# Scores of an attention stage in four column tiles of TensorE, and its values copied out of PSUM by ScalarE

## The chip, the cores and the metric

The kernel runs on one core of a Trainium2 chip. The metric is the device time in microseconds (us) of one execution, as the median of several runs. A profile comes from one further execution.

## The reference

A small language-model tower: a convolution over embedded tokens, a gated attention, a mixture of experts, a second attention and a second mixture of experts, each added to the running activations `h` (16 batches, 1,024 tokens, 64 channels). The change concerns the first attention, of 8 heads of 32 channels:

```python
qkv = normed @ W_qkv.T
q, k, v = jnp.split(qkv, 3, axis=-1)
gate = jax.nn.sigmoid(to_heads(x @ W_gate.T + b_gate))
scores = jnp.einsum('bhid,bhjd->bhij', q, k) * D ** (-0.5)
attn = jax.nn.softmax(scores, axis=-1)
out = jnp.einsum('bhij,bhid->bhjd', attn, v) * gate
out = out.transpose(0, 2, 1, 3).reshape(B, N, H * D)
return x + out @ W_final.T + b_final
```

The sum runs over the queries i, so the output of a head is v transposed times attn, and the softmax's sum of each query can be divided out of v instead of attn.

## The kernel before, in words

Stages follow one another: convolution (to about 270 us), the first attention (`emit_attention0`, line 553), the first mixture of experts, the second attention, the last mixture. Each is one block in which every engine runs its own instruction stream over the batches; `turns` (line 601) emits a first part with the preparation of batch 0, then batch 0, then a hardware loop over batches 1 to 14 (its body is one batch, written out, so 14 passes with 13 branches back), then batch 15.

A batch of the first attention has 64 units: 2 groups of 4 heads, 8 tiles of 128 queries, 4 heads. The order of all work is a list of events written by hand (`batch_events`, line 504), which each engine walks in the same order and takes what is its own. For every unit u:

- `score`: TensorE multiplies 128 queries of a head by its 1,024 keys into one slot of `ring`, a ring of three PSUM tiles of 128 x 1,024 in f32. q and k are split in f16 high and low parts and stacked, 96 rows, so one f16 matmul per half of 512 keys gives the score (line 653). VectorE takes the negated maximum per query out of the slot (line 716), ScalarE the exponential with that bias, into `exps`, with its sum (line 766), and frees the slot.
- `av`, eight units later: for one quarter of the keys, four heads, v divided by the sums (`vz`, 128 queries x 32 channels, stationary) times the exponentials (256 columns, f32), each head in its own 32 columns of the array and 32 partitions of `outT` (line 667). Each of these four f32 matmuls is two instructions in the trace.
- every fourth unit `values`: the reciprocal of the sums on VectorE (line 723), the product with v on GpSimd (line 797).

Between the units stand the other ring events, for which a slot of the same ring is taken in turn: in `OWN`, the q, k, v and gate of group 1 of this batch after units 8, 12, 27 and 29; in `PREV`, the projection of the previous batch after 14 and 34; in `NEXT`, the transposed input (xT) of the next batch after 32 and its q, k, v and gate of group 0 after 40, 48, 56 and 58. After unit 8 and 40 VectorE also multiplies a finished `outT` by the gate (line 728). `READER` says which engine reads a slot: ScalarE ("act") for score, q, k and gate, VectorE ("dve") for xT, v and proj. TensorE waits, ahead of writing a slot, for the semaphore of the engine that read it last (`slot_free`), and the reader waits for `item_done` of its own kind. ScalarE's copy of q and k is line 775, its gate line 779; VectorE's copy of v is line 737, its projection's add line 744.

Of the kernel before, what the change touches and what calls it, by code (L numbers as in the profile page):

```python
# [29 lines left out]
P = 128  # L30
# [443 lines left out]

READER = {"score": "act", "q": "act", "k": "act", "gate": "act", "xT": "dve", "v": "dve", "proj": "dve"}

OWN = {8: ("q", 1), 12: ("k", 1), 15: ("high_q", 1), 17: ("low_q", 1), 18: ("high_k", 1), 20: ("low_k", 1),
       27: ("v", 1), 29: ("gate", 1)}  # L480
# [72 lines left out]
def emit_attention0(nc, h_sb, stats, ident, w):  # L553
    mean, r1, r2 = stats[:, 0, :], stats[:, 2, :], stats[:, 3, :]
    schedule = attention_schedule()
    with ExitStack() as ctx:
# [69 lines left out]
        @block.tensor  # L626
        def _(pe):
            slot_free["act"].open(pe)
            out_free.open(pe)
            w.wait(pe)  # L630
            pe.wait_ge(w_scaled.sem, w_scaled.take())

            def body(b, b_next, events):
                unread = 0
                for e in events:
                    if e.kind in READER:
                        tile = ring[e.slot]
                        if e.kind == "score" and e.n % (TILES * HG) == 0:
                            stack = stacked[e.group]
                            pe.wait_ge(stack.sem, stack.take(STACK_DMAS * 16))  # L640
                        if e.kind == "xT":
                            pe.wait_ge(staged.sem, staged.take())
                        if e.kind == "proj" and e.final:
                            pe.wait_ge(out_free.sem, out_free.take())
                        free = slot_free[e.slot_reader]
                        unread += (READER[e.kind] == "dve") - (e.slot_reader == "dve")
                        pe.wait_ge(free.sem, free.take())
                        if e.kind == "q" and e.n == 0 and unread:
                            xT_read = slot_free["dve"]
                            pe.wait_ge(xT_read.sem, xT_read.taken + unread)  # L650
                    if e.kind == "score":
                        for j in range(2):
                            last = nc.tensor.matmul(tile[:, j * HALF:(j + 1) * HALF],  # L653
                                                    q_st[e.group][:, e.head, e.tile * P:(e.tile + 1) * P],
                                                    k_st[e.group][:, e.head, j * HALF:(j + 1) * HALF],
                                                    start=True, stop=True)
                        last.then_inc(score_done.sem, 1)
                    elif e.kind == "av":
                        c, first = e.quarter, e.n % TILES == 0
                        if c == 0:  # L660
                            pe.wait_ge(vz_done.sem, vz_done.take())
                        if c == 0 and first:
                            pe.wait_ge(out_free.sem, out_free.take())
                        quarter = slice(c * T // 4, (c + 1) * T // 4)
                        for h in range(HG):

                            last = nc.tensor.matmul(outT[h * DH:(h + 1) * DH, quarter],  # L667
                                                    vz[:, e.n % EG, h * DH:(h + 1) * DH],
                                                    e_sb[:, e.n % EG, h, quarter], start=first and c % 2 == 0,
                                                    stop=e.n % TILES == TILES - 1, skip_group_check=True)  # L670
                        if c == 3:
                            last.then_inc(e_free.sem, 1)
                    elif e.kind == "xT":
                        for t in range(TILES):
                            last = nc.tensor.transpose(tile[:, t * P:(t + 1) * P], yn[:, t, :], ident[:, :])
                        last.then_inc(item_done["dve"].sem, 1)
                    elif e.kind in ("q", "k", "gate"):
                        col = e.n * P + (HEADS * DH if e.kind == "k" else 0)
                        weight, rows = (w_y, UPPER) if e.kind == "gate" else (w_n, LOWER)
                        for j in range(2):  # L680
                            last = nc.tensor.matmul(tile[:, j * HALF:(j + 1) * HALF], weight[rows, col:col + P],  # L681
                                                    xT[rows, j * HALF:(j + 1) * HALF], start=True, stop=True)
                        last.then_inc(item_done["act"].sem, 1)
                    elif e.kind == "v":
                        col = 2 * HEADS * DH + e.n * P
                        for t in range(TILES):
                            last = nc.tensor.matmul(tile[:, t * P:(t + 1) * P], xT[D:P, t * P:(t + 1) * P],
                                                    w_n[D:P, col:col + P], start=True, stop=True)
                        last.then_inc(item_done["dve"].sem, 1)
                    elif e.kind == "proj":  # L690
                        for i in range(TILES // 2):
                            t = e.n * TILES // 2 + i
                            for g in range(GROUPS):
                                last = nc.tensor.matmul(tile[:, i * D:(i + 1) * D], gated[g][:, t * P:(t + 1) * P],
                                                        w_f[:, g, :], start=(g == 0), stop=(g == 1))
                        last.then_inc(item_done["dve"].sem, 1)
                    elif e.kind == "out" and e.final:
                        pe.drain().then_inc(sums_ended.sem, 1)
                for q in (w_scaled, *slot_free.values(), out_free, vz_done, staged, *stacked):
                    q.settle(pe)  # L700
            turns(pe, body)

        @block.vector
        def _(dve):
# [7 lines left out]
            def body(b, b_next, events):  # L712
                for n, e in enumerate(events):
# [4 lines left out]
                    elif e.kind == "values":  # L718


                        if b_next is None and e.n == GROUPS * TILES - 1 and n > len(events) // 2:
                            dve.wait_ge(exps_ended.sem, exps_ended.take())
                        nc.vector.reciprocal(rz[:, e.n % EG, :], zsum[:, e.n % EG, :]).then_inc(rz_done.sem, 1)  # L723
                    elif e.kind == "out":

                        if e.final:
                            dve.wait_ge(sums_ended.sem, sums_ended.take())
                        nc.vector.scalar_tensor_tensor(gated[e.n][:, :], gate[e.n][:, :], 1.0, outT[:, :],
                                                       ALU.add, ALU.mult).then_inc(out_free.sem, 1)
                    elif READER.get(e.kind) == "dve":  # L730
                        done, free, tile = item_done["dve"], slot_free["dve"], ring[e.slot]
                        dve.wait_ge(done.sem, done.take())
                        if e.kind == "xT":
                            nc.vector.tensor_scalar(xT[:, :], tile[:, :], aff[:, 0:1], aff[:, 1:2], ALU.mult,
                                                    ALU.add).then_inc(free.sem, 1)
                        elif e.kind == "v":
                            nc.vector.tensor_copy(v_sb[e.n][:, :, :].rearrange("p t d -> p (t d)"),
                                                  tile[:, :]).then_inc(free.sem, 1)
                        elif e.kind == "proj":
                            last_batch = b_next is None and n >= len(events) - 2  # L740
                            half = TILES // 2
                            at = NB - 1 if last_batch else b - 1
                            h = h_sb[:, bass.ds(at * TILES + e.n * half, half)]
                            nc.vector.tensor_tensor(h, h, tile[:, 0:half * D].rearrange("p (t d) -> p t d", d=D),
                                                    ALU.add).then_inc(free.sem, 1)
# [5 lines left out]
        def _(act):  # L751
# [4 lines left out]
            def body(b, b_next, events):  # L756
                for e in events:
# [15 lines left out]
                    if e.kind in ("q", "k"):  # L773
                        i = 0 if e.kind == "q" else 1
                        nc.scalar.activation(split_in[i][:, :], tile[:, :], ACT.Copy,
                                             scale=(SCALE0, 1.0)[i]).then_inc(free.sem, 1)
                        act.drain().then_inc(copied.sem, 1)
                    elif e.kind == "gate":
                        nc.scalar.activation(gate[e.n][:, :], tile[:, :], ACT.Tanh, bias=b_g[:, e.n:e.n + 1],
                                             scale=0.5).then_inc(free.sem, 1)  # L780
# [1152 lines left out]
```

## Time and profile before

| | |
|---|---|
| median of three runs | 3149.1 us (3148.4 to 3154.37) |
| profiled execution | 3158.7 us, its span 3156.9 us |
| TensorE busy | 2859.9 us, 91% |
| VectorE busy | 2143.6 us, 68% |
| ScalarE busy | 2010.8 us, 64% |
| GpSimd busy | 1099.3 us, 35% |
| mean granted clock of TensorE | 0.955 |
| first reduce of scores in batches 2 and 3 | 91.9 us apart |

The first attention takes some 1,470 of the 3,157 us. Busy time is the time in which at least one instruction of the engine was in flight; matmuls are pipelined and overlap, so that TensorE's busy time is no measure of how full its array is. In a timeline a row merges instructions of one line that follow one another, with their count, their time from first start to last end, and in brackets the idle time of the engine before them and what ended it. PE is TensorE's matmuls, PEld its weight loads, DVE VectorE, ACT ScalarE.

### The profile page before, as it was taken

What the parts mean: (1) busy time and instruction counts of PE and PEld (TensorE: products, weight loads), DVE (VectorE), ACT (ScalarE), POOL (GpSimd) and SP (SyncE); (2) the same over time, 40 slices, a digit from 0 to 9 for tenths busy, and PEclk for the clock granted to TensorE, in tenths of its full rate; (3) what the DMA queues carried; (4) which work ended last, traced back from release to release, by engine and by line L of the source; (5) the groups of instructions that cost most, each with busy time, mean ns of one, the idle gap of its engine ahead of it and who ended that gap; (6) DMA issues with size and microseconds to landing.
All of it is one profiled execution on the core that took longest, in us unless ns stands there. A gap on an engine that the chain in (4) does not pass through costs nothing. (4 is left out here: it accounts for less than half of the span.)

```text
span 3156.9 us, 49153 instructions
## 1 busy us (share of the span) xinstructions
PE 2859.9 (91%) x18838; PEld 1101.4 (35%) x18838; DVE 2143.6 (68%) x3042; ACT 2010.8 (64%) x2973; POOL 1099.3 (35%) x1030
## 2 busy tenths in 40 slices
PE   6885999999999999999999499999997999999475
PEld 3442233333333333333333233333333455455221
DVE  3444888888888888888888744444443545555576
ACT  2324888888888888888888466666663343433153
POOL 5642233223223322322331334444432222222266
PEclk9996999999999999999999699999998999999688
DMA  7640111111011111111111000000000000000011
GB/s 186 182 142 22 40 41 34 27 38 40 25 35 40 35 27 37 40 26 34 40 36 25 0 1 0 0 0 0 0 0 1 1 0 0 0 0 0 4 54 50
DMA packets 59959, 99.67 MB, mean 32 GB/s; under 512 B 22849, under 2 KB 24002, under 8 KB 59906
## 3 DMA queue, kind: packets, MB, share of 16 engines
q1 hardware_dynamic: 48130, 56.99, 7.2%
q0 software_dynamic: 11776, 41.97, 4.6%
q8 instruction: 33, 0.54, 0.1%
q14 instruction: 20, 0.16, 0.0%
HBM read 44.37 MB, written 4.19 MB: 15 GB/s over the span
## 5 line engine op out<-in xcount | busy, mean ns | idle before, releaser
L716 DVE TENSOR_REDUCE nmax<-ring 128x1 f32<-128x1024 f32 x1024 | 1189.8, 1212 | 124.1 <-PE ring L653 122.9
L766 ACT ACTIVATE exps<-ring,nmax 128x1024 f32<-128x1024 f32 x1024 | 1140.2, 1113 | 203.4 <-DVE nmax L716 202.0
L667 PE MATMUL outT<-exps,vz 128*32 128x256 f32 x8192 | 641.7, 391 | 1.6 <-POOL vz L797 1.1
L653 PE MATMUL ring<-k_stack,q_stack 96*128 96x512 f16 x2048 | 619.4, 387 | 21.4 <-DMA k_stack<-split_lo 13.8
L797 POOL TENSOR_TENSOR vz<-v,rz 128x128 f32<-128x128 f32 x257 | 102.5, 399 | 1040.3 <-DVE rz L723 955.4
L1036 ACT ACTIVATE hid<-hps,b 128x1024 f32<-128x1024 f32 x256 | 283.5, 1114 | 210.4 <-PE hps L963 210.4
L667 PEld LDWEIGHTS outT<-exps,vz 128*32 128x32 f32 x8192 | 169.0, 108 | 420.0 <-issue 338.9
L1429 DVE TENSOR_SCALAR a<-sps 128x1024 f32<-128x1024 f32 x128 | 156.2, 1220 | 211.7 <-PE sps L1330 210.1
L1463 ACT ACTIVATE a<-a 128x1024 f32<-128x1024 f32 x128 | 135.3, 1057 | 252.7 <-DVE a L1429 252.7
L653 PEld LDWEIGHTS ring<-k_stack,q_stack 96*128 96x128 f16 x2048 | 120.7, 98 | 458.6 <-ACT exps L766 313.8
L984 PE MATMUL yps<-hid,w 128*64 128x512 f32 x1024 | 270.4, 607 | 2.5 <-ACT hid L1036 1.0
L1341 PE MATMUL ops<-a,v 128*128 128x512 f32 x512 | 243.5, 598 | 10.7 <-ACT a L1463 10.1
L1090 POOL TENSOR_TENSOR acc<-acc,term 128x512 f32<-128x512 f32 x112 | 142.5, 1272 | 302.2 <-DVE term L1217 302.2
L962 PE MATMUL hps<-xs,w1h 128*128 128x512 f16 x512 | 197.4, 386 | 5.2 <-issue 5.2
L766 ACT ACTIVATION_READ_ACCUMULATOR exps<-ring,nmax 128x1 f32 x1024 | 197.4, 193 | 0.0
L963 PE MATMUL hps<-xs,w1l 128*128 128x512 f16 x512 | 194.8, 381 | 0.0
L1217 DVE SCALAR_TENSOR_TENSOR term<-yps,b,wb 128x512 f32<-128x512 f32 x112 | 84.1, 751 | 141.0 <-PE yps L984 132.1
L244 POOL DMA_INDIRECT win<-in_table,idx x128 | 121.5, 949 | 86.6 <-PE psT L262 62.3
L681 PE MATMUL ring<-xT,w_qkv 64*128 64x512 f32 x256 | 131.8, 637 | 16.3 <-ACT exps L766 14.8
L262 PE MATMUL psT<-ident,win 128*128 128x128 f32 x640 | 95.6, 293 | 53.6 <-DVE winT L365 27.1
L1306 POOL TENSOR_TENSOR a_ql<-a_q,a_qh 128x1024 f16<-128x1024 f32 x16 | 42.0, 2628 | 281.9 <-DVE a_qh L1438 281.9
L365 DVE COPY winT<-psT 128x640 f32<-128x640 f32 x64 | 52.7, 823 | 126.2 <-PE psT L262 126.2
(238 smaller groups left out, 3696.3 us busy)
## 6 DMA issues: line engine op xcount, KB each, us to landing
q_stack<-split_hi SPq DMA_DIRECT2D x256, 64.0 KB, 2.0
k_stack<-split_hi SPq DMA_DIRECT2D x256, 64.0 KB, 2.0
q_stack<-split_lo SPq DMA_DIRECT2D x128, 64.0 KB, 2.0
k_stack<-split_lo SPq DMA_DIRECT2D x128, 64.0 KB, 2.0
out_h<-h SPq DMA_DIRECT2D x16, 256.0 KB
win<-in_table,idx POOLq DMA_INDIRECT x128, 3.9
w1f<-in_m_w SPq DMA_DIRECT2D x2, 512.0 KB
w<-in_m_w SPq DMA_DIRECT2D x1, 512.0 KB
```

Source lines behind the costliest of these rows:

```text
L653: last = nc.tensor.matmul(tile[:, j * HALF:(j + 1) * HALF], q_st[e.group][:, e.head, e.tile * P:(e.tile + 1) * P], k_st[e.group][:, e.head ...
L667: last = nc.tensor.matmul(outT[h * DH:(h + 1) * DH, quarter], vz[:, e.n % EG, h * DH:(h + 1) * DH], e_sb[:, e.n % EG, h, quarter], start=f ...
L716: nc.vector.tensor_reduce(nmax[:, e.head:e.head + 1], ring[e.slot][:, :], axis=AX.X, op=ALU.max, negate=True).then_inc(max_done.sem, 1)
L766: nc.scalar.activation(e_sb[:, k, e.head, :], tile[:, :], ACT.Exp, bias=nmax[:, e.head:e.head + 1], scale=1.0, accum_out=zsum[:, k, e.head ...
L962: nc.tensor.matmul(hps[ht % 2][:, cols], w1h[:, ht, :], xs[par][:, cols], start=True, stop=False)
L963: last = nc.tensor.matmul(hps[ht % 2][:, cols], w1l[:, ht, :], xs[par][:, cols], start=False, stop=True)
L984: last = nc.tensor.matmul(yps[expert % 2][half * D:(half + 1) * D, :], w2_sb[:, ht, :], hid[ht % 2][:, half * HALF:(half + 1) * HALF], sta ...
L1036: nc.scalar.activation(hid[ht % 2][:, :], hps[ht % 2][:, :], ACT.Gelu, bias=b1_sb[:, ht:ht + 1], scale=1.0 / WS).then_inc(gelu_done.sem, 1)
L1090: step(nc.gpsimd.tensor_tensor(acc[:, :], acc[:, :], term[e % 2][:, :], ALU.add))
L1341: last = nc.tensor.matmul(ops_[:, cols], v_sb[par][:, m * P:(m + 1) * P], a_sb[m % 2][:, cols], start=(m == 0), stop=(m == TILES - 1), ski ...
L1429: nc.vector.tensor_scalar(a_sb[m % 2][:, :], sps[m % 2][:, :], 0.0, S1 ** -0.5, ALU.max, ALU.mult).then_inc(relu_done.sem, 1)
L1463: nc.scalar.activation(a_sb[m % 2][:, :], a_sb[m % 2][:, :], ACT.Square).then_inc(a_ready.sem, 1)
```

## The change

The score's two matmuls per slot become eight: for each half of the keys, four with 32 queries each, in the array's four column tiles and the slot's four groups of 32 partitions. The reader of v becomes ScalarE, with an activation that copies, in place of VectorE's copy; TensorE signals ScalarE when v is done.

```diff
-READER = {"score": "act", "q": "act", "k": "act", "gate": "act", "xT": "dve", "v": "dve", "proj": "dve"}
+READER = {"score": "act", "q": "act", "k": "act", "gate": "act", "xT": "dve", "v": "act", "proj": "dve"}
...
                     if e.kind == "score":
                         for j in range(2):
-                            last = nc.tensor.matmul(tile[:, j * HALF:(j + 1) * HALF],
-                                                    q_st[e.group][:, e.head, e.tile * P:(e.tile + 1) * P],
-                                                    k_st[e.group][:, e.head, j * HALF:(j + 1) * HALF],
-                                                    start=True, stop=True)
+                            for c in range(HG):
+                                rows = slice(c * DH, (c + 1) * DH)
+                                last = nc.tensor.matmul(tile[rows, j * HALF:(j + 1) * HALF],
+                                                        q_st[e.group][:, e.head, e.tile * P + c * DH:
+                                                                      e.tile * P + (c + 1) * DH],
+                                                        k_st[e.group][:, e.head, j * HALF:(j + 1) * HALF],
+                                                        start=True, stop=True)
                         last.then_inc(score_done.sem, 1)
...
-                        last.then_inc(item_done["dve"].sem, 1)
+                        last.then_inc(item_done["act"].sem, 1)
...
-                        elif e.kind == "v":
-                            nc.vector.tensor_copy(v_sb[e.n][:, :, :].rearrange("p t d -> p (t d)"),
-                                                  tile[:, :]).then_inc(free.sem, 1)
...
+                    elif e.kind == "v":
+                        nc.scalar.activation(v_sb[e.n][:, :, :].rearrange("p t d -> p (t d)"), tile[:, :],
+                                             ACT.Copy).then_inc(free.sem, 1)
```

HG is 4 (heads of a group), DH 32, P 128, HALF 512.

## Rows read from the trace of the kernel before

**Rows 1.** The page, busy time of each engine, share of the span, and instructions.
```profile
PE 2859.9 (91%) x18838; PEld 1101.4 (35%) x18838; DVE 2143.6 (68%) x3042; ACT 2010.8 (64%) x2973; POOL 1099.3 (35%) x1030
```
**Rows 2.** Windows, one turn: PE, PEld, DVE, ACT, POOL busy (count), PEclk, DMA share, GB/s.
```profile
1112.90:1204.80 91.90, 90.62 (x740) 30.03 (x736) 81.08 (x88) 79.92 (x135) 27.82 (x30) 1.00 0.14 34
```
**Rows 3.** Groups by line, 310 to 1700 us: busy us, mean ns; idle before.
```profile
L775 ACT ACTIVATE split_in<-ring 128x1024 f32<-128x1024 f32 x60 | 61.0, 1016 | 0.2
L737 DVE COPY v<-ring 128x1024 f32<-128x1024 f32 x30 | 36.7, 1224 | 31.6 <-PE ring L687 31.6
```
**Rows 4.** Timeline of TensorE's matmuls, plain units: start us, us, instructions.
```profile
1035.69 1.07 PE L667 MATMUL outT<-exps,vz 128*32 128x256 f32 x16
...
1047.07 0.61 PE L653 MATMUL ring<-k_stack,q_stack 96*128 96x512 f16 x2
1047.61 0.64 PE L667 MATMUL outT<-exps,vz 128*32 128x256 f32 x8
1048.18 0.61 PE L653 MATMUL ring<-k_stack,q_stack 96*128 96x512 f16 x2
```
**Rows 5.** Timeline of VectorE over one turn of the loop.
```profile
1112.50 0.17 DVE L723 RECIPROCAL rz<-zsum 128x4 f32<-128x4 f32 x1
...
1117.34 4.58 DVE L716 TENSOR_REDUCE nmax<-ring 128x1 f32<-128x1024 f32 x4
...
1132.30 2.36 DVE L716 TENSOR_REDUCE nmax<-ring 128x1 f32<-128x1024 f32 x2 [1.79 <-PE ring L653]
...
1136.04 0.42 DVE L744 TENSOR_TENSOR h<-h,ring 128x256 f32 x1 [1.30 <-PE ring L694]
...
1152.41 1.22 DVE L737 COPY v<-ring 128x1024 f32<-128x1024 f32 x1 [1.05 <-PE ring L687]
1153.55 2.35 DVE L716 TENSOR_REDUCE nmax<-ring 128x1 f32<-128x1024 f32 x2
1157.07 1.23 DVE L716 TENSOR_REDUCE nmax<-ring 128x1 f32<-128x1024 f32 x1 [1.18 <-PE ring L653]
...
1204.45 0.17 DVE L723 RECIPROCAL rz<-zsum 128x4 f32<-128x4 f32 x1
```
**Rows 6.** Timeline of all engines late in a stretch of plain units.
```profile
1055.87 0.19 ACT L766 ACTIVATION_READ_ACCUMULATOR exps<-ring,nmax 128x1 f32 x1
...
1056.11 0.60 PE L653 MATMUL ring<-k_stack,q_stack 96*128 96x512 f16 x2
...
1057.24 0.60 PE L653 MATMUL ring<-k_stack,q_stack 96*128 96x512 f16 x2
...
1058.22 1.19 DVE L716 TENSOR_REDUCE nmax<-ring 128x1 f32<-128x1024 f32 x1
```
**Rows 7.** Timeline of matmuls in later stages, where type or shape changes.
```profile
1837.59 0.38 PE L963 MATMUL hps<-xs,w1l 128*128 128x512 f16 x1
1837.90 0.65 PE L984 MATMUL yps<-hid,w 128*64 128x512 f32 x2
...
2542.53 0.38 PE L1330 MATMUL sps<-a_qh,a_kl 128*128 128x512 f16 x1
2542.74 1.88 PE L1341 MATMUL ops<-a,v 128*128 128x512 f32 x4
```
**Rows 8.** DMA queues: span (33 packets), 295 to 470 us (10); a stack's issue, landing.
```profile
q8 instruction: 33, 0.54, 0.1%
...
q8 instruction: 10, 0.16, 0.4%
...
q_stack<-split_hi SPq DMA_DIRECT2D x256, 64.0 KB, 2.0
```
**Rows 9.** Timeline of one line's matmuls in the last stage, behind two idle times.
```profile
3067.78 1.13 PE L1769 MATMUL m_hps<-m_yT,m_w1s 64*128 64x512 f32 x4 [2.42 <-DVE m_w2s L1847]
...
3076.65 2.08 PE L1769 MATMUL m_hps<-m_yT,m_w1s 64*128 64x512 f32 x4 [2.99 <-DVE m_w2s L1847]
```

## The prediction

> **What bounds the kernel now.** I read first the busy times and one turn of the attention loop. Over the span TensorE is busy 91%, VectorE 68%, ScalarE 64% [rows 1]; in one turn (one batch) of 91.90 us TensorE is busy 90.62, VectorE 81.08, ScalarE 79.92, at full granted clock [rows 2]. So TensorE looks like the bound, and any saving on it like a saving of time. The timelines inside the turn say otherwise, and they are what I go by.
>
> TensorE first [rows 4]. A unit (one score pair, one "av" event) goes from 1047.07 to 1048.18, 1.11 us. Sixteen instructions of L667 take 1.07 us where eight take 0.64: a further round of four column tiles costs (1.07 - 0.64) / 2 = 0.215 us. The unit has four rounds' worth of columns (two score halves, two av rounds), 0.86 us, and takes 0.25 us more. That is spent where the matrix shape changes from 128 to 32 columns and back.
>
> VectorE next [rows 5]. Four reduces take 4.58 us plus 0.08 for the reciprocal's step: 1.15 to 1.17 us per unit, slower than TensorE's 1.11. In stretches of plain units TensorE gains on VectorE until the ring of three slots stops it. The slot-limited state is in [rows 6]: the accumulator read of an exp starts at 1055.87 and lasts 0.19, the score into that slot starts at 1056.11, the next at 1057.24 (1.13 later, the pace of reduce and exp), and its reduce at 1058.22, 0.98 after it. A score needs only 0.65 us to be ready for its reduce (0.61 of the pair [rows 4] and some 0.04 of signalling), so there are about 0.3 us of slack, and a faster TensorE gains nothing there. VectorE is idle only around the eleven other ring events of a batch (q, k, v, gate, xT, proj), because TensorE then spends 1.0 to 2.0 us more and three slots can't cover that. The eleven gaps between reduces from 1112.50 to 1204.45 sum to 17.4 us; examples are the 1.79 ahead of 1132.30, the 1.30 ahead of the proj add, and 1.05 + 1.22 for v at 1152.41 [rows 5].
>
> **Part 1, the score in four column tiles.** Per unit, 2 matmuls and 2 loads become 8 and 8; columns streamed stay the same if four tiles run together, as those of L667 do. Does the drain go? From f16 to f32 at one shape the next matmul starts 0.21 us after the last (2542.53 to 2542.74), from 128*128 to 128*64 0.31 us (1837.59 to 1837.90) [rows 7]. So shape costs, type doesn't: two times 0.1 us and the ramp of the first round go, and the unit falls from 1.11 to about 0.87 us. Over 1,024 units that is 0.24 x 1,024 = 246 us of TensorE. Almost none of it is on the path:
> - plain stretches: VectorE's pace, gain 0;
> - a gap at a special event is (special's time on TensorE) + (score start to next score start) + 0.65 - (lag of the last reduce behind its score) - 1.21. The lag starts at 0.65 behind a special, now grows by 1.13 - 0.87 = 0.26 per unit instead of 0.02, and ends at its limit of some 0.95 in either kernel. So only events soon behind another gain: k of group 1 (lag 0.65 before, 0.95 now; gap 1.79 to 1.57), the first proj (1.72 to 1.25), k of group 0 (1.63 to 1.54), xT and the second proj (0.06 each), two units after the q's and the loop's turn (0.18 together). The q's, slot-limited before, gain nothing and lose 0.03 each, since four tiles staggered by some ns end a little later.
> Sum: 0.22 + 0.47 + 0.09 + 0.12 + 0.18 - 0.06 = 1.02 us a batch.
>
> **Part 2, v on ScalarE.** VectorE loses a copy of 1.22 us, ScalarE gains one like L775's, 1.02 us [rows 3], twice a batch. It's not 1.22 us that is won: of the gap of 2.19 us the reduce behind could only start when its score is there, at 1.62. Gain 0.57. The lag with which VectorE comes to gate, two units on, was 1.28 and is now 0.92, so gate's gap grows from 1.18 to 1.30. Net 0.45, 0.9 us a batch. On ScalarE the copy stands in front of the next exp, which waits for the reduce: v is ready about 0.6 us ahead of that reduce, the copy ends 0.7 us after it starts, the exp would start 1.25 us after. It's hidden with 0.5 us to spare; if v came later than that, each would cost up to 1.02 us x 31 = 32 us. The wait that it adds stands on ScalarE ahead of one exp; TensorE waits for that slot only three events later.
>
> Together 1.9 us a batch; over 15.5 batches' worth 29 us. Bounds: 20 (the lags grow less than taken) and 37 us.
>
> **Part 3, the code grows.** One turn has 736 loads and about 736 matmuls in TensorE's stream [rows 2]; the change adds 12 instructions to each of 64 units, 768: from 1,472 to 2,240, half as much again. The queue that brings instructions moved 10 packets of 16 KB in the 175 us of the first two batches' code, and only 33 in the whole span [rows 8]: five to six a turn, so 13 turns more would need some 70. The loop's code stays on the chip. No row shows a loop of over 1,472 doing so. [...] Price: one packet is 0.4% x 16 x 175 / 10 = 1.1 us of an engine [rows 8], the lower bound. Upper bound: with the 2.0 us from issue to landing of a stack's DMA in front, 3.1. I take 2.4: the issue itself holds SyncE some 0.6 us of these 2.0, which a fetch needn't. TensorE has no slack at the turn, so it falls on VectorE in full: 13 x 2.4 = 31 us (14 to 40). With it TensorE idles 2.8 us a turn, and behind idles of this size the clock falls at times: behind 2.99 us four matmuls of L1769 took 2.08 us, behind 2.42 the same four 1.13 [rows 9]. At the lower level a unit takes 1.7 us; two of them cost 2 x (1.7 - 1.13) + 0.3 = 1.4 us. I take a third of the turns, 6 us (0 to 18).
> [...]
>
> **Sum.** -29 + 31 + 6 = +8 us: 3149.1 + 8 = 3157 us. The profiled execution (3158.7, its span 3156.9) stands 9.6 above the median; its counterpart would be 3167.
>
> **The rivals.**
> 1. The code stays on the chip: only -29, 3120 us (3112 to 3129). For it: the code stays today, and nothing in the trace shows an end of the store. Against: the body grows by half, beyond anything shown. This one ends faster; it decides as soon as the fetch at the turn costs less than 29 / 13 = 2.2 us with no fall of the clock.
> 2. Four f16 tiles don't overlap as the f32 ones of L667 do (each streams the same k columns, twice as many per matmul). If only two run together a score takes 0.86 us instead of 0.43, the unit 1.3 us, over VectorE's 1.15: 64 x 0.15 = 10 us a batch, 3149 + 160 = 3310 or more. It decides once a score takes over 0.7 us. Against it: L667 at four tiles, at the same bytes per round.
> 3. The drain stays (96 rows against 128, say). Then only v's 0.9 us a batch is won, 14 us, and the longer code costs its 31: 3149 - 14 + 31 = 3166; without the fetch 3135.
> 4. TensorE is the bound after all: 3149 - 246 = 2903. The slot-limited rows speak against it.
> [...] No row prices a 32-column f16 load; it would matter only if four loads of a round took over 0.215 us in their hidden place, and the sum would then move towards rival 2.
>
> **How the numbers follow.** Forecast 0.60; rival 1 0.26; rival 2 0.05; rival 3 0.07; rival 4 0.02. The forecast's own range: -37 + 14 = -23 to -20 + 40 + 18 = +38, in practice 3138 to 3180. With rival 1 the range is 3116 to 3180. This measurement tells some 0.2% (6 us) from no change: faster is below 3142.8, slower above 3155.4. Faster: rivals 1 and 4 and a little of the forecast and of 3, 0.32; same 0.25; slower 0.43.
>
> **What would show it.** Right: units with score to score of 0.87 us behind a special, 1.13 in plain stretches; gaps of about 1.6 us at v, 1.57 at k, 1.25 at the first proj; reduce and exp of unchanged duration; instruction packets in every turn (some 9), and a gap of over 2 us on VectorE at each loop turn that isn't there today. Wrong: no packets in the turns (rival 1), matmuls of a round starting far apart (2), 0.31 us from score to av (3), no slot waits (4), or an exp that waits for the copy of v.

## The result, and the profile after

The changed kernel takes 3220.8 us (3218.6 to 3222.6), the kernel before 3151.7 us in the same runs: a ratio of 1.0219, with a 95% interval of 1.0201 to 1.0237. It is slower, as forecast, but by 69 us where 8 were forecast, and above the range of 3116 to 3180. Its profiled execution has a span of 3219.3 us.

First the page of the changed kernel: busy times, the clock in 40 slices, and the queue that brings instructions.

```profile
PE 2799.0 (87%) x24982; PEld 1215.7 (38%) x24982; DVE 2111.2 (66%) x3010; ACT 2039.3 (63%) x3005; POOL 1099.8 (34%) x1030
...
PEclk9996999999999999999999879999997999999788
...
q8 instruction: 185, 3.03, 0.4%
```

TensorE is busy 61 us less than before [rows 1] and the kernel 69 us longer; 185 packets of instructions where 33 came [rows 8]. Between 470 and 1640 us, while the loop turns, the queue moved 133 and in the kernel before none: there the loop's code did stay on the chip. Where they are asked for is shown by the branch back of the attention's loop on TensorE (line 605, view of one source line: duration min/median/max in ns), in the kernel before:

```profile
L605 PEldq COMPARE_BRANCH  x14: 76/208/209, 469.2 to 1664.5; - x14
```

and in the changed one:

```profile
L605 PEldq COMPARE_BRANCH  x14: 76/3468/3892, 463.3 to 1729.1; - x14
```

The branch that is taken lasts 3.47 us instead of 0.21. (The minimum is the last, which falls through.) The timeline of TensorE's matmuls and loads behind one such turn, changed kernel:

```profile
856.70 1.04 PE L655 MATMUL ring<-k_stack,q_stack 96*32 96x512 f16 x8 [3.75 <-issue]
...
858.36 0.63 PE L655 MATMUL ring<-k_stack,q_stack 96*32 96x512 f16 x1
...
859.51 0.14 PEld L655 LDWEIGHTS ring<-k_stack,q_stack 96*32 96x32 f16 x7 [1.43 <-issue]
...
860.77 1.49 PE L655 MATMUL ring<-k_stack,q_stack 96*32 96x512 f16 x8
...
862.48 1.49 PE L655 MATMUL ring<-k_stack,q_stack 96*32 96x512 f16 x8
```

There are two pauses, not one: 3.75 us ahead of the first unit, and 1.43 us on the loads after one matmul of the second, where the trace names nothing that is missing. Behind them a unit takes 1.71 us (860.77 to 862.48): the granted clock is 0.50 there. The windows of the turn say so (columns as in [rows 2]):

```profile
763.00:860.00 97.00, 87.25 (x1128) 37.27 (x1132) 79.24 (x85) 81.78 (x137) 27.89 (x29) 0.96 0.14 34
856.00:863.00 7.00, 5.78 (x53) 2.24 (x57) 3.15 (x3) 2.35 (x4) 0.00 (x0) 0.50 0.02 5
863.00:870.00 7.00, 6.39 (x91) 2.64 (x83) 6.24 (x8) 5.61 (x10) 0.80 (x2) 0.84 0.00 0
```

VectorE over the turn and the batch behind it, which answers to [rows 5]:

```profile
852.78 0.17 DVE L726 RECIPROCAL rz<-zsum 128x4 f32<-128x4 f32 x1
...
857.79 1.23 DVE L719 TENSOR_REDUCE nmax<-ring 128x1 f32<-128x1024 f32 x1 [3.73 <-PE ring L655]
860.60 1.23 DVE L719 TENSOR_REDUCE nmax<-ring 128x1 f32<-128x1024 f32 x1 [1.58 <-PE ring L655]
862.30 1.23 DVE L719 TENSOR_REDUCE nmax<-ring 128x1 f32<-128x1024 f32 x1 [0.48 <-PE ring L655]
...
864.01 1.23 DVE L719 TENSOR_REDUCE nmax<-ring 128x1 f32<-128x1024 f32 x1 [0.40 <-PE ring L655]
865.60 3.49 DVE L719 TENSOR_REDUCE nmax<-ring 128x1 f32<-128x1024 f32 x3 [0.36 <-PE ring L655]
...
879.18 2.36 DVE L719 TENSOR_REDUCE nmax<-ring 128x1 f32<-128x1024 f32 x2 [1.54 <-PE ring L655]
...
882.96 4.62 DVE L719 TENSOR_REDUCE nmax<-ring 128x1 f32<-128x1024 f32 x4
...
899.56 2.36 DVE L719 TENSOR_REDUCE nmax<-ring 128x1 f32<-128x1024 f32 x2 [1.61 <-PE ring L655]
903.32 1.23 DVE L719 TENSOR_REDUCE nmax<-ring 128x1 f32<-128x1024 f32 x1 [1.40 <-PE ring L655]
...
950.21 0.17 DVE L726 RECIPROCAL rz<-zsum 128x4 f32<-128x4 f32 x1
```

From 852.78 to 950.21 this batch takes 97.4 us where it took 91.95. The five waits at the turn sum to 6.6 us. The pace between the ring events is as it was: four reduces in 4.62 us. The gaps at the other ring events have changed: 1.54 at k (1.79 before), 1.61 at v (2.19), 1.40 at gate (1.18, so this one grew). All eleven sum to 16.1 us instead of 17.4, so 1.3 us of the 1.9 that were forecast for a batch are gained here. The part on the matmuls did its work; the turn took more than it back.

### The profile page after: what moved, and what is told of

Read it like the earlier page. It is cut to its first block and busy times, and to the rows that moved or that the text cites. A ratio compares the mean times of both kernels' runs of the same rounds, so it can differ in the third digit from the quotient of the medians.

```text
span 3219.3 us, 61440 instructions
## 1 busy us (share of the span) xinstructions
PE 2799.0 (87%) x24982; PEld 1215.7 (38%) x24982; DVE 2111.2 (66%) x3010; ACT 2039.3 (63%) x3005; POOL 1099.8 (34%) x1030
## 5 line engine op out<-in xcount | busy, mean ns | idle before, releaser
L655 PE MATMUL ring<-k_stack,q_stack 96*32 96x512 f16 x8192 | 674.8, 398 | 140.8 <-issue 60.2
L670 PE MATMUL outT<-exps,vz 128*32 128x256 f32 x8192 | 655.3, 393 | 3.6 <-POOL vz L800 3.1
L655 PEld LDWEIGHTS ring<-k_stack,q_stack 96*32 96x32 f16 x8192 | 161.9, 97 | 572.4 <-ACT exps L766 396.7
L670 PEld LDWEIGHTS outT<-exps,vz 128*32 128x32 f32 x8192 | 251.6, 113 | 246.8 <-POOL vz L800 51.6
L811 POOL TENSOR_TENSOR split_lo<-split_in,split_hi 128x1024 f16<-128x1024 f32 x64 | 136.9, 2139 | 5.0
```

The lines of the kernel that those rows point to most:

```text
L655: last = nc.tensor.matmul(tile[rows, j * HALF:(j + 1) * HALF], q_st[e.group][:, e.head, e.tile * P + c * DH: e.tile * P + (c + 1) * DH], k ...
L811: nc.gpsimd.tensor_tensor(lo[i][:, :], split_in[i][:, :], hi[i][:, :], ALU.subtract).then_inc(split_done.sem, 1)
```

## The experiments

Theory F: the loss is TensorE's instruction fetch at the loop's turn, since the loop's body of 2,240 matmuls and loads no longer stays on the chip as that of 1,472 did. Rivals: the tiled score is slow in itself or lowers the clock by itself; or v on ScalarE holds up the exps.

**The halves of the change.** v_only takes the kernel before and moves v alone:

```diff
-READER = {..., "v": "dve", "proj": "dve"}
+READER = {..., "v": "act", "proj": "dve"}
...
-                        last.then_inc(item_done["dve"].sem, 1)
+                        last.then_inc(item_done["act"].sem, 1)
...
-                        elif e.kind == "v":
-                            nc.vector.tensor_copy(v_sb[e.n][:, :, :].rearrange("p t d -> p (t d)"),
-                                                  tile[:, :]).then_inc(free.sem, 1)
...
+                    elif e.kind == "v":
+                        nc.scalar.activation(v_sb[e.n][:, :, :].rearrange("p t d -> p (t d)"), tile[:, :],
+                                             ACT.Copy).then_inc(free.sem, 1)
```

> The kernel before with v copied out by ScalarE alone. Theory F (the loss comes from instruction fetches at the loop's turn, which the longer tiled code brings): 1,472 matmuls and loads a turn as before, no fetch in the loop; of each of 31 gaps around v 0.57 us is won and 0.1 given back at gate, but gate's gap grows more here, since TensorE's unit stays at 1.11 us: some 0.3 us net each, 5 to 14 us faster, 3138 to 3147 us. Rival S (the copy on ScalarE holds up the exps): slower by up to 31 x 1.0 = 31 us, and exps that start later than 34 ns behind their reduce at the two v's.

Measured: 3152.6 us against 3153.7 for before, ratio 0.9998 (0.9989 to 1.0007): nothing. From one batch's first projection add to the next one's it is 91.95 us in both traces. Its VectorE timeline, around v and gate of group 1:

```profile
875.52 2.35 DVE L716 TENSOR_REDUCE nmax<-ring 128x1 f32<-128x1024 f32 x2 [1.59 <-PE ring L653]
879.65 1.23 DVE L716 TENSOR_REDUCE nmax<-ring 128x1 f32<-128x1024 f32 x1 [1.77 <-PE ring L653]
```

v's gap fell from 2.19 to 1.59 and gate's rose from 1.18 to 1.77: the sum is 3.36 against 3.37. The copy hid on ScalarE as forecast, but VectorE came to gate just as much earlier, and waited there for TensorE. Both my figure and rival S missed.

tiles_only is the other half, the eight matmuls of the diff with v left on VectorE.

> The kernel before with the score in four column tiles alone, v still on VectorE. Theory F: instruction packets in every turn and the long gaps at the turn as with the whole change; 3221 plus the 5 to 14 us that v's part gave, 3226 to 3235 us. Rival S: if the copy on ScalarE were the loss, this would be near or below 3151 us.

Measured: 3223.3 us, ratio 1.0222 (1.0208 to 1.0236), the whole loss. Rival S is out. My 3226 to 3235 stood too high, as it counted on a gain from v's move that isn't there. Its gaps at v and gate:

```profile
900.24 1.22 DVE L740 COPY v<-ring 128x1024 f32<-128x1024 f32 x1 [1.05 <-PE ring L690]
901.38 2.34 DVE L719 TENSOR_REDUCE nmax<-ring 128x1 f32<-128x1024 f32 x2
904.56 1.23 DVE L719 TENSOR_REDUCE nmax<-ring 128x1 f32<-128x1024 f32 x1 [0.83 <-PE ring L655]
```

2.19 and 0.83 are 3.02, and with the whole change 1.61 and 1.40 are 3.01. The copy's place moves the wait and not the end of it.

**The same work without a loop on TensorE.** In after_straight only TensorE's stream is written out:

```diff
-            with eng.Fori(1, NB - 1) as b:
-                body(b, b + 1, schedule[2])
+            if straight:
+                for b in range(1, NB - 1):
+                    body(b, b + 1, schedule[2])
+            else:
+                with eng.Fori(1, NB - 1) as b:
+                    body(b, b + 1, schedule[2])
...
-            turns(pe, body)
+            turns(pe, body, straight=True)
```

> The whole change, but TensorE's instruction stream of the first attention written out for all 16 batches, with no loop and so no branch back; the other engines keep their loops. The work is the same. Theory F: packets come ahead of need in straight code, no stall at the batch boundaries, no fall of the clock there; the batch takes 90.4 to 90.6 us (eleven gaps of 16.2 us instead of 17.4) and the kernel 3151 - 15 x 1.4 = 3130 us (3122 to 3136). Rival T (the tiled score is slow in itself, or lets the clock fall by itself because TensorE waits for slots): no better than 3200 us, and the half clock stays in the attention. A streaming rival: the fetch of straight code doesn't keep up, 3,500 us or more.

Measured: 3131.0 us, ratio 0.9932 (0.9919 to 0.9946), 90 us less than with the loop. The same matmuls, faster than before by 0.7%: rival T is out, and so is the rival on streaming. A batch takes 90.4 us, twelve of them within 0.01 us of each other, although straight code brings 113 packets in the stretch from 470 to 1640 us: none of them costs a wait that shows.

before_straight, the control, is the same edit to the kernel before.

> The kernel before with TensorE's stream of the first attention written out for all batches. The control of the run before: the branch costs 0.2 us and TensorE's slack hides most of it. Theory F: 3147 to 3152 us, the same as before within 0.1%. Rival: straight code itself is worth something or costs something, which would then have to be taken off the run of the whole change.

Measured: 3151.7 us, ratio 0.9991 (0.9982 to 1.0000). At most 0.2% is the loop's own; a batch takes 91.8 us instead of 91.95. So of the 22.7 us that the straight change gains some 20 are the tiles'.

tiles_straight leaves v on VectorE in straight code.

> The score in four column tiles alone, v still on VectorE, TensorE's stream written out: the share of v's move where nothing stalls. The prediction gave v's move 0.45 us net a v, 14 us in all: this would be 3145 us. By the traces of the halves (v's gap 2.19 and gate's 0.83 with tiles alone, 1.61 and 1.40 with both: 3.02 each time) it's worth nothing: 3131 us, within 3 us of the whole change in straight code.

Measured: 3133.2 us, ratio 0.9932 (0.9918 to 0.9945), the very ratio of the whole change in straight code, and a batch takes the same 90.4 us. v's move is worth nothing here either: the intervals leave it some 4 us, and not the 14 of the prediction.

**Size alone.** before_pair has nothing of the change; TensorE's loop body is two batches:

```diff
-                with eng.Fori(1, NB - 1) as b:
-                    body(b, b + 1, schedule[2])
+                with eng.Fori(0, (NB - 2) // 2) as r:
+                    body(r * 2 + 1, r * 2 + 2, schedule[2])
+                    body(r * 2 + 2, r * 2 + 3, schedule[2])
```

> The kernel before with nothing of the change, but TensorE's loop of the first attention written as two batches per pass (seven passes, six branches back): some 2,944 matmuls and loads a pass, the work and its order the same. Theory F (a loop body longer than the store pays at each branch back, whatever is in it): instruction packets through the whole attention, a branch of over 3 us instead of 0.2 at each of the six turns and the fall of the clock behind it, 6 to 8 us each, 3153 + 36 to 48 = 3189 to 3201 us. Rival C (the stall needs the tiled instructions, or 64 units' worth of them): within 3150 to 3158 us.

Measured: 3187.0 us, ratio 1.0104 (1.0084 to 1.0124): 34 us over before at six branches, 5.7 us each, a little under my figure. The branch, and then the packets in its loop (470 to 1660 us):

```profile
L606 PEldq COMPARE_BRANCH  x7: 76/3631/3787, 562.9 to 1699.4; - x7
```

```profile
q8 instruction: 88, 1.44, 0.5%
```

The kernel before, with 128-column scores, pays the same stall once its body is too long (2,970 instructions a pass in the trace). That settles that the tiles are not the cause, only their number of instructions.

**How much stays.** mix32 tiles the scores of the first 32 units of a batch only, 1,856 matmuls and loads a pass:

```diff
+                        tiled = e.n < 32
                         for j in range(2):
-                            for c in range(HG):
-                                rows = slice(c * DH, (c + 1) * DH)
+                            for c in range(HG if tiled else 1):
+                                n = DH if tiled else P
+                                rows = slice(c * n, (c + 1) * n)
```

> The whole change, but the score in four column tiles only in the first 32 of a batch's 64 units: 1,472 + 384 = 1,856 matmuls and loads a pass. [...]

Measured: 3196.3 us, ratio 1.0138 (1.0119 to 1.0156). Had the loop stayed, my estimate was 3153 - 15 x 0.8 = 3141 us. 111 packets came from 470 to 1640 us: 1,856 don't stay. Against the straight change's 3131.0 a turn costs 5.0 us.

```profile
L605 PEldq COMPARE_BRANCH  x14: 76/3405/3679, 468.3 to 1710.8; - x14
```

This run also shows what the fall of the clock costs. Behind 11 of its 13 turns the clock fell, behind 2 it didn't, though the pause was as long as at some of the others. One turn of each kind, in the timeline of matmuls and in stretches of 5 us (columns as in [rows 2]):

```profile
855.37 1.04 PE L657 MATMUL ring<-k_stack,q_stack 96*32 96x512 f16 x8 [3.35 <-issue]
...
1142.26 0.61 PE L657 MATMUL ring<-k_stack,q_stack 96*32 96x512 f16 x8 [3.36 <-issue]
```

```profile
855.00:860.00 5.00, 4.63 (x44) 2.12 (x48) 2.58 (x3) 1.78 (x3) 0.00 (x0) 0.50 0.01 3
1142.00:1147.00 5.00, 4.26 (x72) 1.89 (x72) 4.08 (x5) 2.82 (x5) 0.40 (x1) 1.00 0.02 3
```

From this branch to the next the first takes 95.8 us, the second 94.2. Over all thirteen passes it's 94.2 where the clock stayed and 94.9 to 96.6 where it fell, so a fall costs 0.7 to 2.4 us, some 1.7 in the mean.

**What a turn costs.** after_head0 lays the loop's first instruction on the start of a block of 256 (the size of a packet: in after_straight 113 packets bring 14,472 matmuls and 14,464 loads); after_hint announces the branch at the top of the pass; after_hint_head0 does both:

```diff
-                with eng.Fori(1, NB - 1) as b:
+                with nc.Fori(1, NB - 1, engines=OrderedEngineSet([eng.engine]), head_slot={eng.engine: 0}) as b:
...
-                with eng.Fori(1, NB - 1) as b:
+                with nc.Fori(1, NB - 1, engines=OrderedEngineSet([eng.engine]), hint_back_edge=True) as b:
```

> [...]
```profile
L606 PEldq COMPARE_BRANCH  x15: 76/3364/3826, 370.0 to 1703.9; - x15
```

```profile
L606 PEldq COMPARE_BRANCH  x14: 80/355/385, 464.5 to 1677.9; - x14
```

```profile
L606 PEldq COMPARE_BRANCH  x15: 80/355/380, 376.5 to 1648.6; - x15
```

The two with an aligned head have a fifteenth branch, at 370 and 376 us, where the loop is entered. The minimum is again the last branch, which isn't taken. In the matmuls behind a turn, the aligned head (first fence) has the first pause and no second, and the hint (second fence) has no first pause but a longer second one:

```profile
846.94 1.05 PE L657 MATMUL ring<-k_stack,q_stack 96*32 96x512 f16 x8 [3.64 <-issue]
...
848.60 1.09 PE L657 MATMUL ring<-k_stack,q_stack 96*32 96x512 f16 x8
```

```profile
839.85 1.05 PE L657 MATMUL ring<-k_stack,q_stack 96*32 96x512 f16 x8 [2.23 <-issue]
```

Against the straight 3131.0, per turn of 13: the change 6.9 us; with the head aligned 5.1; with the hint 3.0; with both 0.8. So the second block's wait with its share of half clock is worth 1.8 us beside the first (6.9 - 5.1) and 2.2 alone (3.0 - 0.8), the first's 3.9 or 4.3. Both rivals on the two waits are out, and a third cost is at most the 0.8. The three still refetch (172, 173 and 160 packets in all): the refetch itself costs at most the 0.8 us a turn, the waits the rest. after_hint_head0 came out just above the 3131 to 3140 I gave.

**A version that fits.** sel tiles only 14 of the 64 units, those that stand soon behind another ring event. Four of them (28, 29, 57 and 58) stand between v and gate, where the prediction gave the tiles nothing and tiles_only showed a gain:

```diff
+FAST = (11, 12, 13, 14, 28, 29, 31, 32, 34, 45, 46, 57, 58, 61)
...
-                        tiled = e.n < 32
+                        tiled = e.n in FAST
```

sel_head0 is the same with the head aligned.

> The whole change, but the score in four column tiles only in 14 of a batch's 64 units, those that come soon behind another ring event (units 11 to 14, 28, 29, 31, 32, 34, 45, 46, 57, 58, 61) and never directly behind one whose matmuls have 128 rows and 128 columns (xT, proj), where the score of 96*128 followed without a drain. 1,472 + 168 = 1,640 matmuls and loads a pass. Theory F: if 1,640 stay, no packets in the loop and the gain of the straight code, the gaps at proj even shorter (1.25 instead of 1.42): 3124 to 3134 us. If they don't (1,856 didn't), a stall of 3.3 us and its half clock at 13 turns: 3180 to 3200 us. Rival W (the gain needs the tiles in all units): with the loop staying, no better than 3145 us.

> As the run before, with the loop's first instruction on the start of a fetched block, so that its 1,640 matmuls and loads lie in seven blocks of 256 instead of seven or eight. Theory F: the count of blocks decides; 1,486 instructions lay in six or seven and stayed, 1,870 in eight or nine and didn't. [...] If the same as the run without it in both time and packets, the head's place is of no account here.

Measured: 3128.8 us, ratio 0.9919 (0.9906 to 0.9933), and 3128.2 us, ratio 0.9915 (0.9901 to 0.9929). The alignment is of no account; both are 0.8% faster than the kernel before, and faster than the change. The branch and the whole span's packets of sel:

```profile
L606 PEldq COMPARE_BRANCH  x14: 76/208/209, 464.9 to 1638.5; - x14
```

```profile
q8 instruction: 35, 0.57, 0.1%
```

1,640 matmuls and loads stay, 1,856 don't; where between them the limit lies, no run shows. And 14 tiled scores of 64 give at least what 64 give in straight code (90.3 us a batch against 90.4): rival W is out, and with it any thought that TensorE's 246 us were worth something elsewhere.

## Why the prediction was wrong, point by point

**What bounds it: right.** Plain stretches kept VectorE's pace, and rival 4 (2903 us) never came near.

**Part 1, the tiles: right in kind, too low in the sum.** The drain went (of the 0.25 us that a unit took over the 0.86 of its four rounds, 0.02 is left), and four f16 tiles overlap: eight matmuls take 0.62 us where two untiled ones took 0.61. The unit behind k in the changed kernel's timeline:

```profile
878.51 0.62 PE L655 MATMUL ring<-k_stack,q_stack 96*32 96x512 f16 x8
...
879.39 0.61 PE L655 MATMUL ring<-k_stack,q_stack 96*32 96x512 f16 x8
```

0.88 us where 0.87 was given and 1.11 stood before. Rivals 2 and 3 are out. What I overlooked: behind the matmuls of 128*128 of proj the untiled score of 96*128 starts earlier than the tiled one. The proj event of the changed kernel and of sel (untiled score behind it):

```profile
880.36 2.00 PE L697 MATMUL ring<-w_fin,gated 128*128 128x64 f32 x16
...
882.29 0.61 PE L655 MATMUL ring<-k_stack,q_stack 96*32 96x512 f16 x8
```

```profile
874.95 2.00 PE L700 MATMUL ring<-w_fin,gated 128*128 128x64 f32 x16
876.78 0.60 PE L658 MATMUL ring<-k_stack,q_stack 96*128 96x512 f16 x2
```

1.93 against 1.83 us: 0.1 us at two events a batch. (From xT to the score behind it it's 1.04 us before and 1.10 in the change, but 1.10 in sel too.) The first proj's gap came to 1.42 and not 1.25. On the other side the tiles were given nothing at gate, where they take 0.35 us twice a batch. In straight code they gain 1.4 us a batch (91.8 to 90.4), and 1.02 were given.

**Part 2, v on ScalarE: wrong.** v's gap fell to 1.61 as given (1.62), and the copy was hidden. But the 0.9 us a batch was counted on top of the tiles' gain, and it isn't there: at gate the tiles alone had already taken what v's move could. Gate's gap with tiles alone is 0.83, not the 1.18 that I took as its start. Worth 14 us in the sum, 0 in the runs. Two errors of opposite sign, v's 14 us too much and gate's gain left out of the tiles, brought the total near: 29 us given, 20 to 23 measured, at the low end of the bounds of 20 to 37. That is luck as much as working.

**Part 3, the code: right that the loop would no longer stay, wrong in its price, and this is the step that failed.** The sum had "13 x 2.4 = 31 us (14 to 40)" for the fetch and "a third of the turns, 6 us (0 to 18)" for the clock, 37 us together. Both were the author's estimates. Measured are 3220.8 - 3131.0 = 90 us, 6.9 a turn, beyond both bounds together (58). The prediction's bounds, added up as it gives them, end at 3187 us; the range stopped at 3180 without a reason, and neither reaches 3220.8. Three sizes were off:
- one fetch was priced at 2.4 us with 3.1 as the upper bound. No run shows the 2.4: the branch waits 3.47 - 0.21 = 3.3 us. A stack's DMA was no bound for it.
- one wait a turn was in the sum, and there are two. One wait, 17 loads and 17 matmuls run ahead of the second pause of 1.43 us, which is gone when the head is laid on the start of a block (after_head0); from this I estimate that the head lies some 35 instructions before a block's end. (The expectations say 18 and 20, which counts the loads and not the matmuls.) The next block's wait, with its half clock, adds 1.8 us a turn (after_head0).
- the clock fell at all thirteen turns (0.50 over 5 us behind each), not at a third, and stayed low for some 9 us (0.50 from 856 to 863, 0.84 over the next seven) instead of two units. By subtraction, 6.9 less 3.3 and 1.4 of plain waiting and at most 0.8 of the turn's own, it's 1.4 to 2.2 us a turn. mix32, whose clock didn't always fall, gives some 1.7 for one fall. So the prediction's 1.4 for a fall was near, and its number of falls was wrong.

The five to six packets a pass were estimated from the 10 of the first two batches [rows 8]. before_straight bears them out: 74 packets from 470 to 1640 us, 12.7 batches of 91.8 us, 5.8 each. The blocks of 256 instructions in the expectations are borne out by after_straight: 113 packets for 12.9 passes of 2,254 instructions (with the waits), 258 each.

That 2,240 matmuls and loads would not stay was the author's estimate: no row ahead of the result shows a limit, only that 1,472 stay. The measurement decides: 1,856 (1,870 with waits and branch) are refetched, 1,640 (1,654) stay. Why the limit lies between them is not shown.

Rival 1 (3120 us, the code stays) has its counterparts in after_straight, 3131.0, and in sel, 3128.8: it was the right picture of the kernel without the fetch, some 8 us too fast. Of the signs listed for a right prediction all came but the first proj's gap (1.42 for 1.25), and none of those for a wrong one: the price of the turn was the part that no sign guarded.

## What to carry to other kernels

Before more instructions are put into a hardware loop, count them per pass and engine: here a pass of about 1,650 on TensorE stays on the chip, one of 1,870 costs some 5 us at each turn and one of 2,254 some 7, more than the 1.4 us that 64 faster scores bring. Then put the finer instructions only where the timeline shows them on the path, or take the loop away, or announce the branch and align its head (here 0.8 us a turn were left of 6.9). And a wait that is taken from one engine is worth only what the next event doesn't take back: judge v's copy and the gate behind it by the sum of their gaps (3.37 us before, 3.36 in v_only).

## What the runs showed of the hardware that was not expected

- A taken branch to code that must be fetched lasts 3.4 to 3.6 us in the median (3.36 in after_head0, 3.41 in mix32, 3.47 in the change, 3.63 in before_pair) where it lasts 0.21 when the code is there. With the hint it lasts 0.36.
- Bringing straight code cost nothing that could be measured (before_straight, 0.9991), and in after_straight, at 16 KB in about 10 us (113 packets in 1,170 us), no wait shows.
- Behind the branch a second wait can stand: 1.43 us in the change, 17 loads and 17 matmuls on; in after_head0, with the head at a block's start, there is none.
- A pause of 3.64 us on TensorE is followed by a granted clock of 0.50 for some 5 us (after_head0), with a unit at 1.7 us instead of 0.88. A pause of 3.36 us was followed by a clock of 1.00 at one turn of mix32, and one of 3.35 by 0.50 at another.
